# Hot-table lookups of 512 rows, shared by two groups of a recommendation tower

**Trace summary.** How to read it: one execution, slowest core, us unless ns; L and a number is a source line. 1 busy time by engine, 2 the same in 40 slices (tenths; PEclk the granted TensorE clock), 3 DMA queues, 4 the chain that set the end, 5 groups by cost and what they waited for, 6 DMA issues and landing times.

```text
span 392.6 us, 15153 instructions
## 1 busy us (share of the span) xinstructions
PE 355.3 (91%) x6322; PEld 330.9 (84%) x6322; DVE 282.0 (72%) x1061; ACT 229.5 (58%) x494; POOL 269.3 (69%) x285
## 2 busy tenths in 40 slices
PE   0777689579999999999999999999999999999987
PEld 0766678479899988999899988999899988998777
DVE  2999899648288966799288967799388957795620
ACT  3547432754658548484658548584658538484952
POOL 6777777777777777777777777777777777700240
PEclk9968989889999999999999999999999999999999
DMA  7987445225332352325332342325232242200000
GB/s 236 324 263 222 125 121 158 70 64 145 84 82 51 82 154 57 81 59 155 80 80 56 82 156 53 84 55 154 80 80 52 79 129 58 54 19 9 5 13 2
DMA packets 20739, 38.39 MB, mean 98 GB/s; under 512 B 7072, under 2 KB 9696, under 8 KB 20672
## 3 DMA queue, kind: packets, MB, share of 16 engines
q0 software_dynamic: 8864, 17.25, 17.4%
q1 hardware_dynamic: 10688, 18.86, 15.3%
q10 hardware_dynamic: 1120, 1.32, 1.0%
HBM read 36.53 MB, written 0.01 MB: 93 GB/s over the span
## 4 chain that ended last, share of the span: by engine, by line
PE 78%; DVE 12%; ACT 3%; issue 2%; DMA 2%; SPq 1%; DVEq 0%
PE fill_ps L515 21%; PE fill_ps L516 21%; PE pair_ps L531 12%; PE mlp_ps L544 9%; PE fill_ps L498 7%; DVE one_hot L770 6%; PE mlp_ps L562 5%; DVE table_lo L744 4%; DMA work<-tbl_d 2%; ACT work L413 1%; DVE work L413 1%; SPq L372 1%; ACT et L651 1%; PE mlp_ps L579 1%; PE fill_ps L554 1%
## 5 line engine op out<-in xcount | busy, mean ns | idle before, releaser
L476 POOL DMA_INDIRECT rows<-tbl_d,ids_sb x262 | 260.9, 996 | 81.4 <-issue 77.7
L770 DVE TENSOR_SCALAR one_hot<-hot_ids 128x256 fp32r<-128x256 f32 x770 | 188.7, 308 | 28.9 <-PE fill_ps L516 11.7
L515 PE MATMUL fill_ps<-one_hot,table_hi 128*128 128x256 f32 x738 | 188.9, 295 | 19.7 <-DVE one_hot L770 14.8
L516 PE MATMUL fill_ps<-one_hot,table_lo 128*128 128x256 f32 x738 | 184.2, 288 | 0.0
L515 PEld LDWEIGHTS fill_ps<-one_hot,table_hi 128*128 128x128 f32 x738 | 145.5, 197 | 22.0 <-issue 14.8
L516 PEld LDWEIGHTS fill_ps<-one_hot,table_lo 128*128 128x128 f32 x738 | 145.9, 198 | 0.2
L413 ACT COPY work<-pair_ps 26x112 f32<-26x112 f32 (+1 forms) x276 | 65.5, 237 | 51.6 <-PE pair_ps L531 45.4
L639 ACT COPY et<-fill_ps 128x512 f32<-128x512 f32 (+1 forms) x66 | 75.1, 1268 | 13.8 <-PE fill_ps L498 13.4
L413 DVE COPY work<-pair_ps 26x112 f32<-26x112 f32 (+1 forms) x172 | 44.4, 258 | 46.6 <-PE pair_ps L531 44.5
L651 ACT COPY et<-fill_ps 128x512 f32<-128x512 f32 (+1 forms) x44 | 49.1, 1151 | 42.5 <-PE fill_ps L516 40.4
L531 PEld LDWEIGHTS pair_ps<-et 128*26 128x26 f32 x4096 | 45.3, 103 | 22.0 <-issue 12.7
(11 more groups left out here) (41 smaller groups left out, 117.1 us busy)
## 6 DMA issues: line engine op xcount, KB each, us to landing
hot_ids<-ids_hot_d SPq DMA_DIRECT2D x39, 256.0 KB, 3.7
rows<-tbl_d,ids_sb POOLq DMA_INDIRECT x262, 3.5
work<-tbl_d SPq DMA_DIRECT2D x5, 640.0 KB, 4.2
work<-tbl_d SPq DMA_DIRECT2D x4, 512.0 KB, 6.0
w_sb<-w_d ACTq DMA_DIRECT2D x5, 256.0 KB, 3.4
hot_ids<-ids_hot_d SPq DMA_DIRECT2D x7, 128.0 KB, 3.4
w_sb<-tbl_d SPq DMA_DIRECT2D x1, 640.0 KB, 4.1
w_sb<-tbl_d SPq DMA_DIRECT2D x1, 512.0 KB, 8.7
```

What stands on the lines that cost most here:

```text
L476: nc.gpsimd.indirect_dma_start(out=rows[:, t, c, :], out_offset=None, in_=tables[f], in_offset=bass.IndirectOffsetOnAxis(ap=ids_sb[:, tile ...
L515: nc.tensor.matmul(to, table_hi[:, CHUNK_AT[k] + c, :], hot, start=(c == 0), stop=False)
L516: last = nc.tensor.matmul(to, table_lo[:, CHUNK_AT[k] + c, :], hot, start=False, stop=(c == CHUNKS_OF[k] - 1))
L770: last = nc.vector.tensor_scalar(one_hot[:, (first + c - c0) % ONE_HOT_RING, :], ids, float(c), None, ALU.is_equal)
```

**Starting point.**

| | before |
|---|---|
| median of 3 runs | 396.18 us |
| the profiled execution's own time | 394.61 us |
| its span | 392.6 us |
| PE busy | 355.3 us (91%) |
| DVE busy | 282.0 us (72%) |
| ACT busy | 229.5 us (58%) |
| POOL busy | 269.3 us (69%) |

**Task.**

```python
e = stack([tbl_f[ids[:, f]] for f in range(27)], axis=1)   # (2048, 27, 128)
z = einsum('bfd,bgd->bfg', e, e)[:, tril_i, tril_j]        # 351 pairs
h = concatenate([z, dense_ctx], axis=1)                    # 367
h = relu(h @ W_top1 + b_top1)                              # 512
h = relu(h @ W_top2 + b_top2)                              # 256
y = h @ W_top3                                             # (2048, 1)
```

**Change tried.** Twelve tables are hot instead of eleven in groups 1 to 7. From group 1 on, half of these tables are looked up in a group for its 256 rows and the next group's 256 at once: one one-hot of 128x512 and one matmul of 512 columns for each chunk and part. The first half of the bank is copied to `et`, the second to `park`, and in the next group from `park` to `et`. Odd groups do tables 0 to 5 (50 chunks), even ones 6 to 11 (60 chunks). Group 1 also looks up tables 6 to 11 for itself alone, two to a bank, and group 7 does tables 0 to 5 for itself alone, three fills in all. The one-hot ring holds 24 tiles of 256 columns instead of 20, the ring of ids 5 instead of 6, and the DMA scratch is set to 4,096 bytes. Cold tables go from 16 to 15 in groups 1 to 7.

```diff
-N_HOT = [8, 11, 11, 11, 11, 11, 11, 11]
+N_HOT = [8, 12, 12, 12, 12, 12, 12, 12]
...
-IDS_RING = 6
-ONE_HOT_RING = 20
+IDS_RING = 5
+ONE_HOT_RING = 24
...
+HALF = MOST_HOT // 2
...
 def hot_fills(g):
-    return [(k, min(2, N_HOT[g] - k)) for k in range(0, N_HOT[g], 2)]
+
+    ours = range(HALF) if g % 2 else range(HALF, MOST_HOT)
+    if g == 0:
+        return [(k, 2, 1) for k in range(0, N_HOT[0], 2)]
+    if g == GROUPS - 1:
+        return [(k, 2, 1) for k in ours[::2]]
+    both = [(k, 1, 2) for k in ours]
+    return both + ([(k, 2, 1) for k in range(HALF, MOST_HOT, 2)] if g == 1 else [])
+
+
+def parked(g):
+
+    return [k for k, _, groups in hot_fills(g - 1) if groups == 2] if g > 0 else []
+
+
+def unparked_with(step):
+
+    _, g, j = step
+    each = -(-len(parked(g)) // len(hot_fills(g)))
+    return range(j * each, min((j + 1) * each, len(parked(g))))
...
-        steps += cold[0][:2] + [hot[3]] + cold[0][2:4] + hot[4:] + cold[0][4:]
+        steps += cold[0][:2] + hot[3:4] + cold[0][2:4] + hot[4:] + cold[0][4:]
...
+def parts(k, groups):
+
+    n = CHUNKS_OF[k]
+    return ((0, 3), (3, 6), (6, n)) if groups == 2 else halves(k)
...
+        park = sb("park", [P, HALF, COLS])
...
-                    to = bank[:, (k - k0) * COLS:(k - k0 + 1) * COLS]
-                    for half, (c0, c1) in enumerate(halves(k)):
-                        part, first = PARTS[step, k, half]
+                    to = bank[:, (k - k0) * COLS:(k - k0 + groups) * COLS]
+                    for i, (c0, c1) in enumerate(parts(k, groups)):
+                        part, first = PARTS[step, k, i]
                         pe.wait_ge(hot_made, part + 1)
                         for c in range(c0, c1):
-                            hot = one_hot[:, (first + c - c0) % ONE_HOT_RING, :]
+                            hot = one_hot_at(first + (c - c0) * groups, groups)
                             nc.tensor.matmul(to, table_hi[:, CHUNK_AT[k] + c, :], hot, start=(c == 0), stop=False)
                             last = nc.tensor.matmul(to, table_lo[:, CHUNK_AT[k] + c, :], hot,
                                                     start=False, stop=(c == CHUNKS_OF[k] - 1))
...
             def move_hot(step):
                 _, g, j = step
-                k0, n = hot_fills(g)[j]
-                slot = ORDER.index(HOT[k0])
-
+                k0, n, groups = hot_fills(g)[j]
                 if j == 0:
                     wait_count(act, pair_full, g * PAIR_BANKS)
+                for at in unparked_with(step):
+                    if at == 0:
+                        act.wait_ge(fill_moved, 1 + EMPTIED["hot", g - 1, HALF - 1])
+                    nc.scalar.copy(et[:, :, slot_of(parked(g)[at])], park[:, at, :]).then_inc(unparked, 1)
                 act.wait_ge(hot_used, parts_through(step))
-                nc.scalar.copy(et[:, :, slot:slot + n].rearrange("p r f -> p f r"),
-                               fill_psum(step)[:, 0:n * COLS].rearrange("p (f r) -> p f r", f=n)
-                               ).then_inc(fill_moved, 1)
+                if groups == 2:
+                    nc.scalar.copy(et[:, :, slot_of(k0)], fill_psum(step)[:, 0:COLS])
+                    wait_count(act, unparked, unparked_through(step))
+                    nc.scalar.copy(park[:, j, :], fill_psum(step)[:, COLS:2 * COLS]).then_inc(fill_moved, 1)
+                else:
+                    nc.scalar.copy(et[:, :, slot_of(k0):slot_of(k0) + n].rearrange("p r f -> p f r"),
+                                   fill_psum(step)[:, 0:n * COLS].rearrange("p (f r) -> p f r", f=n)
+                                   ).then_inc(fill_moved, 1)
...
             def make_one_hots(step, k):
 
                 slot = HOT_FILL[step] % IDS_RING
-                k0 = hot_fills(step[1])[step[2]][0]
-                ids = hot_ids[:, slot, (k - k0) * COLS:(k - k0 + 1) * COLS].bitcast(F32)
+                k0, _, groups = hot_fills(step[1])[step[2]]
+                ids = hot_ids[:, slot, (k - k0) * COLS:(k - k0 + groups) * COLS].bitcast(F32)
                 dve.wait_ge(hot_ids_local, localised_through(HOT_FILL[step]))
-                for half, (c0, c1) in enumerate(halves(k)):
-                    part, first = PARTS[step, k, half]
-                    wait_count(dve, hot_used, parts_in_the_way(first + c1 - c0))
+                for i, (c0, c1) in enumerate(parts(k, groups)):
+                    part, first = PARTS[step, k, i]
+                    wait_count(dve, hot_used, parts_in_the_way(first + (c1 - c0) * groups))
 
                     wait_count(dve, hot_made, part)
                     for c in range(c0, c1):
-                        last = nc.vector.tensor_scalar(one_hot[:, (first + c - c0) % ONE_HOT_RING, :], ids,
+                        last = nc.vector.tensor_scalar(one_hot_at(first + (c - c0) * groups, groups), ids,
                                                        float(c), None, ALU.is_equal)
                     last.then_inc(hot_made, 1)
...
-    nc = bacc.Bacc("TRN2", target_bir_lowering=False, num_devices=1)
+    nc = bacc.Bacc("TRN2", target_bir_lowering=False, num_devices=1, dynamic_dma_scratch_size=4096)
```

More of the change, by code:

```diff
@@ L41 @@
 ORDER = COLD + HOT[:LEAST_HOT]
-MOST_COLD = FEATURES - LEAST_HOT
+MOST_COLD, LEAST_COLD = FEATURES - LEAST_HOT, FEATURES - MOST_HOT
 CHUNKS_OF = [-(-VOCAB[f] // P) for f in HOT]
@@ L169, in halves @@
     return (0, n // 2), (n // 2, n)
+def parts(k, groups):
+    n = CHUNKS_OF[k]
+    return ((0, 3), (3, 6), (6, n)) if groups == 2 else halves(k)
 def one_hot_parts():
-    found, chunk = {}, 0
+    found, place, ends = {}, 0, []
     for step in HOT_FILL:
-        k0, n = hot_fills(step[1])[step[2]]
+        k0, n, groups = hot_fills(step[1])[step[2]]
         for k in range(k0, k0 + n):
-            for half, (c0, c1) in enumerate(halves(k)):
[L179 to L185, removed]
+            for part, (c0, c1) in enumerate(parts(k, groups)):
+                found[step, k, part] = len(found), place
+                place += (c1 - c0) * groups
+                ends.append(place)
+    return found, ends
+PARTS, PART_ENDS = one_hot_parts()
 def runs_of(step):
-    k0, n = hot_fills(step[1])[step[2]]
+    k0, n, groups = hot_fills(step[1])[step[2]]
+    if groups == 2:
+        return [(CHUNKS_OF[k0], 0, 2)]
     widths = CHUNKS_OF[k0:k0 + n]
@@ L200, in parts_through, with parts_through_table @@
     return max(number for (s, _, _), (number, _) in PARTS.items() if s == step) + 1
+def parts_through_table(k):
+    return sum(len(parts(i, 1)) for i in range(min(k + 1, N_HOT[0])))
 def parts_in_the_way(end):
@@ L289, in build @@
         ids_sb = sb("ids_sb", [P, TILES * FEATURES], I32)
-        rows = sb("rows", [P, GROUP_TILES, MOST_COLD, DIM])
+        all_rows = sb("rows", [P, GROUP_TILES, LEAST_COLD, DIM])
         hot_ids = sb("hot_ids", [P, IDS_RING, 2 * COLS], I32)
@@ L302, in build @@
         b1_sb, b2_sb, w3_sb = vectors[:, 0:K2], vectors[:, K2:K2 + M2], vectors[:, K2 + M2:K2 + 2 * M2]
-        y_row = sb("y_row", [1, COLS])
-        work = sb("work", [P, max(SLOTS + K2 + M2, (RAW_SLOTS - 1) * MAX_CHUNKS * DIM // COLS), COLS])
+        park = sb("park", [P, HALF, COLS])
+        work = sb("work", [P, max(SLOTS + K2 + M2 + 1, (RAW_SLOTS - 1) * MAX_CHUNKS * DIM // COLS), COLS])
         spent_ids = hot_ids[:, :, :].rearrange("p s (h c) -> p (s h) c", c=COLS).bitcast(F32)
@@ L310, in build @@
         low_cols = [home[:, 0:LOW_SLOTS, :] for home in homes_of_pairs]
+        y_row = work[0:1, SLOTS + K2 + M2, :]
         h1, h2 = work[:, SLOTS:SLOTS + K2, :], work[:, SLOTS + K2:SLOTS + K2 + M2, :]
@@ L336, in build @@
         fill_moved = sem("fill_moved")
+        unparked = sem("unparked")
         pair_full = sem("pair_full")
@@ L377, in gathered, with rows @@
             return 16 * sum(cold_fills(i)[j][1] for i in range(g + 1) if j < len(cold_fills(i)))
+        def rows(t, c):
+            if c < LEAST_COLD:
+                return all_rows[:, t, c, :]
+            n = t * (MOST_COLD - LEAST_COLD) + c - LEAST_COLD
+            return w2_sb[:, n // 2, n % 2 * DIM:(n % 2 + 1) * DIM]
         def fill_psum(step):
@@ L389, in h2_last_psum, with one_hot_at @@
             return (mlp_ps, fill_ps)[t][m][:, 0:P]
+        def one_hot_at(place, groups):
+            at = place % ONE_HOT_RING
+            return one_hot[:, at:at + groups, :].rearrange("p a b -> p (a b)")
         def raw_table(k):
@@ L394, in load_hot_ids @@
         def load_hot_ids(engine, step):
-            _, g, j = step
-            k0, n = hot_fills(g)[j]
             slot = HOT_FILL[step] % IDS_RING
-            engine.dma_start(hot_ids[:, slot, 0:n * COLS],
-                             ids_hot[g, k0 * COLS:(k0 + n) * COLS].partition_broadcast(P)
+            engine.dma_start(hot_ids[:, slot, :], ids_hot[HOT_FILL[step], :].partition_broadcast(P)
                              ).then_inc(hot_ids_in[slot], 16)
@@ L430, in _ @@
```

(37 more changed lines are left out.)

**Outcome.** The kernel now needs 4.6% more time.

The changed kernel takes 414.82 us (median of 10 runs, 411.74 to 415.41), against 396.01 us for the kernel before (10 runs, 395.23 to 397.92). The ratio is 1.046, 95% interval 1.044 to 1.048: 18.8 us slower. The span of the profiled execution goes from 392.6 to 412.5 us, by 19.9 us.

The account below looks back on a forecast made before the run. TensorE was taken to set the pace from 100 us on. Matmuls 0 to +2 us, a front that evens out and 3 to 5 us of waiting at the end were summed to about +3.5 us: 399.5 us, range 391.5 to 407.

Parts of the forecast that it names:

- The side: Whole kernel: slower by over 0.5% at 0.50, within 0.5% at 0.23, faster by over 0.5% at 0.27.
- TensorE sets the pace and gathers are off the path: From 100 us on TensorE limits; the last gather comes some 45 us before the end, so 14 fewer gain nothing.
- GpSimd had slack: From 100 us on GpSimd has slack, issuing one gather about every 1.3 us, 262 of them.
- The smaller DMA scratch as a risk: Gathers: the scratch might hold them back below one per 1.3 us, a risk on the slow side; no size given.
- 840 chunks instead of 770, but the matmuls come out level, 0 to +2 us: TensorE lookups: about 185 us before, 185 to 188 us after; 14 transposes saved are worth under 2 us.
- In front the split of a twelfth table (2 us) and faster one-hots even out, 0 us: Front, on VectorE: splitting the table adds about 2 us to its chain; 512-column one-hots give about as much back.
- TensorE waits 3 to 5 us for ScalarE in group 7: Last group: ScalarE's copies and fills take about 13 us against 7 us of TensorE work, a new 3 to 5 us wait.
- The way to the other side: Wide matmuls at their columns alone and no early TensorE wait for VectorE: about 390 us; faster by over 0.5%: 0.27.

**Why the prediction was wrong.**

The prediction was 399.5 us (391.5 to 407), +3.5 us; measured were 414.8 us, +18.8. The side was right, the size was not. By the prediction's own terms (0 to +2, about 0, and 3 to 5 us) the sum is 3 to 7 us; +3.5 is its low end. The missing 15.3 us are about 5.6 us of matmul work, 4 us in front, 4 us in the last group (8 instead of 3 to 5), and 1.5 us of this adding up.

**The main cause of the 18.8 us is the twelfth hot table.** Put alone into the kernel before, with narrow lookups and no parking, it made 415.2 us of 395.9, as much as the full change. Taken out of the full change, it gave 14.1 us back (414.8 to 400.7). Its ten chunks cost TensorE 2.4 us in each of seven groups, 16.8 us, and the transposes that it saves are 0.23 us a group; TensorE was full, so that is time. GpSimd's saved gathers became waiting: from 105 to 332 us it waited 33.9 us for TensorE with the twelfth table alone, and 2.1 us before.

- *TensorE sets the pace and gathers are off the path*: right. With two gathers a group fewer GpSimd only waited. That GpSimd had slack was hardly so: in the kernel before it waited only 2.1 us for TensorE from 105 to 332 us.
- *The smaller DMA scratch as a risk*: no difference when it was set alone (396.5 against 395.9 us).
- *840 chunks instead of 770, but the matmuls come out level, 0 to +2 us*: this step failed. The count was right; what failed is the credit set against it. The prediction priced a wide matmul at 0.215 to 0.22 us, by the first layer's instructions, which start every 0.22 us but are of another type (float32) and another width (256 columns). It took 0.227 us: 13 ns beyond its columns, as the narrow one had. So 660 wide ones and 360 narrow ones are 193 us, not 185 to 188, and after the transposes the matmul work grew by 6.6 us. The narrow lookups' own rows held that price (0.120 us against 0.107 us of columns at 2.4 GHz).
- *In front the split of a twelfth table (2 us) and faster one-hots even out, 0 us*: this failed too; about 4 us were lost. Group 1 looks up half of its tables for two groups and the rest for itself, and the first layer in it, which marks how far TensorE is, started 17.2 us late (112.7 against 95.5 us), 13.1 of it lookups. With the twelfth table alone it started 2.0 us later than the added chunks explain. TensorE's wait for one-hots stayed (14.4 against 14.8 us). From 80 to 90 us the granted clock was 0.61, against 0.83 before, and in all lookups in front the lower level cost about 3.2 us more than before. That the clock is most of the 4 us is read from single traces that differ by 2 us in this, and no run tested it; with the twelfth table alone the clock there was as low (0.66), with 2.0 us lost.
- *TensorE waits 3 to 5 us for ScalarE in group 7*: right mechanism, undersized. It waited 6.3 us for ScalarE, against 0.8 before, and a further 2.3 us for which the trace names no cause; all its idle time there grew by 7.3 us. The clock, granted at 0.50 from 375 to 381 us (the 1.2 GHz level), cost about 1 us more. Of the 12 us of lookups saved there, 3.9 arrived. Without the six copies from `park` in group 7 the kernel took 411.0 us, 3.8 less; one such copy took 0.75 us, not 0.67.
- *The way to the other side (0.213 us a matmul, one-hots that end the 14.8 us of waiting)*: neither half happened (0.227 us, 14.4 us).

So the wide scheme had 660 times 13 ns, 8.6 us, to give, and gave nothing on balance: with twelve tables wide and narrow are level (414.8 and 415.2 us), with eleven it costs 4.8 us. Most of it was lost in the last group (7.5 us with eleven tables, 8 with twelve). In the five steady groups with eleven tables, the lookups took 5.5 us less, and TensorE gave 4.2 us back before the lookups whose bank ScalarE was still copying to `park`, 2.9 us of it seen as waits. The longer one-hot ring and the shorter ring of ids were changed in no run by themselves.

**What to carry to other kernels.**

When two ways of doing one piece of work load different engines, moving a piece to the full one costs its whole price there: ten chunks at 0.24 us against 0.23 us of transposes. A wider moving operand saves only the fixed part of each matmul; read that part from the same instruction's own spacing (120 ns less 107 ns of columns), not from a neighbour of another type, before trading it for extra copies. Work that is pulled forward from the last group also can take away what covered the other engines' copies there: of 12 us saved only 3.9 came out, with 7.3 us more of idle time.

**What the runs showed of the hardware.**

One thing was not expected: the time beyond the columns was the same 13 ns at 256 and at 512 columns in these alternating fp32r lookups (0.120 and 0.227 us from start to start), with a new weight load for every matmul. At the 1.2 GHz level (granted 0.50) it was not seen: from start to start the same lookups took 0.213 us (from 81.29 us before) and 0.427 us (from 82.17 us after), the columns alone. One-hot making on VectorE went from 309 ns to 446 ns for one of twice the width (means, 110 to 350 us), less than double.
